# Context in two column halves, key projections around the row transposes, keys ahead of query rows in the opening of a gated cross-attention block

**Trace summary.** How to read it: one execution, slowest core, us unless ns; L and a number is a source line. 1 busy time by engine, 2 the same in 40 slices (tenths; PEclk the granted TensorE clock), 3 DMA queues, 4 the chain that set the end, 5 groups by cost and what they waited for, 6 DMA issues and landing times.

```text
span 270.6 us, 5400 instructions; the slowest of 8 cores (269.8 to 270.6 us)
## 1 busy us (share of the span) xinstructions
PE 262.2 (97%) x1993; PEld 184.3 (68%) x1993; DVE 207.6 (77%) x569; ACT 186.9 (69%) x370; POOL 120.1 (44%) x131
## 2 busy tenths in 40 slices
PE   7889989999999999999999999999999999999994
PEld 2478866676667766777676766766554799888882
DVE  6269999999978997997997899987210247657996
ACT  1265415676857867786686685798899768988880
POOL 7197379824912931850780642650240151002440
PEclk9999999999999999999999999999999999999999
DMA  5545757904005104202401600300320000072001
GB/s 131 115 104 107 158 115 166 183 16 116 1 2 159 65 0 140 84 4 75 152 0 26 198 2 1 90 0 0 91 80 0 2 0 0 5 201 110 1 2 39
DMA packets 8837, 18.56 MB, mean 69 GB/s; under 512 B 1791, under 2 KB 4576, under 8 KB 8810
## 3 DMA queue, kind: packets, MB, share of 16 engines
q1 hardware_dynamic: 8810, 18.21, 26.6%
HBM read 11.07 MB, written 2.18 MB: 49 GB/s over the span
## 4 chain that ended last, share of the span: by engine, by line
PE 90%; DVE 6%; issue 1%; ACT 1%; POOL 1%; DVEq 0%; POOLq 0%
PE ps_s L533 20%; PE ps_y L614 18%; PE ps_a L581 13%; PE ps_m L581 4%; DVE max_x L1095 4%; PE ps_a L719 3%; PE ps_m L786 3%; PE ps_a L723 3%; PE ps_a L720 3%; PE ps_s L752 2%; PE ps_s L749 2%; PE ps_s L750 2%; PE ps_s L671 2%; PE ps_a L587 2%; PE ps_y L617 1%
## 5 line engine op out<-in xcount | busy, mean ns | idle before, releaser
L1095 DVE TENSOR_REDUCE max_x<-ps_a 128x1 f32<-128x400 f32 (+1 forms) x190 | 99.7, 565 | 9.3 <-PE ps_a L581 8.8
L926 ACT ACTIVATE probs<-ps_s 128x512 f32<-128x512 f32 x154 | 81.7, 608 | 16.3 <-PE ps_s L533 15.8
L533 PE MATMUL ps_s<-q,kx 128*128 128x512 f32 x223 | 84.9, 412 | 0.0
L581 PE MATMUL ps_a<-kx,q 128*128 128x400 f32 (+1 forms) x190 | 65.8, 375 | 2.1 <-issue 1.9
L1400 POOL TENSOR_SCALAR q<-q_rows,head_mask 128x512 fp32r<-128x512 f32 (+1 forms) x32 | 47.0, 1489 | 10.2 <-DMA q_rows<-q_parts 10.2
L533 PEld LDWEIGHTS ps_s<-q,kx 128*128 128x128 f32 x223 | 41.6, 190 | 10.0 <-ACT probs L926 3.5
L581 PEld LDWEIGHTS ps_a<-kx,q 128*128 128x128 f32 x190 | 35.5, 188 | 13.5 <-issue 5.8
L926 ACT ACTIVATE k_parts<-ps_s 128x512 f32<-128x512 f32 x69 | 37.2, 607 | 5.1 <-PE ps_s L533 5.0
L1095 DVE TENSOR_REDUCE max_x<-ps_m 128x1 f32<-128x400 f32 (+1 forms) x66 | 37.3, 566 | 4.0 <-PE ps_m L581 3.6
L614 PE MATMUL ps_y<-probs,v 128*9 128x256 f32 (+1 forms) x576 | 37.6, 380 | 0.0
L1411 POOL TENSOR_SCALAR_AFFINE_SELECT probs<-probs 128x512 f32<-128x512 f32 x11 | 7.1, 662 | 58.0 <-ACT probs L926 58.0
(11 more groups left out here) (214 smaller groups left out, 411.4 us busy)
## 6 DMA issues: line engine op xcount, KB each, us to landing
ctx_in<-in_ffn_w SPq DMA_DIRECT2D x8, 512.0 KB, 4.1
kx<-k_rows SPq DMA_DIRECT2D x12, 232.1 KB, 3.3
kx<-k_parts SPq DMA_DIRECT2D x9, 232.1 KB, 4.5
k_rows<-up_lo SPq DMA_DIRECT2D x3, 512.0 KB, 9.4
q_rows<-q_parts SPq DMA_DIRECT2D x21, 64.0 KB, 2.5
q<-gate_rows SPq DMA_DIRECT2D x2, 512.0 KB, 6.7
probs<-gate_rows SPq DMA_DIRECT2D x2, 512.0 KB, 8.3
q<-shift_t SPq DMA_DIRECT2D x8, 64.0 KB
```

What stands on the lines that cost most here:

```text
L533: pe.matmul(out, chunk, rows, start=True, stop=True).then_inc(scores_ready, 1)
L581: mm = pe.matmul(out[:, 0:width], q_n[:, i, CROSS, qt * P:(qt + 1) * P], kx[:, g, k0:k0 + width], start=True, stop=True)
L926: act.activation(out, score_banks[score_bank(number)].rearrange("p (i n) -> p i n", n=width), ACT.Exp, scale=SCALE).then_inc(exp_done, 1)
L1095: nc.vector.tensor_reduce(out, src, AX_X, ALU.max).then_inc(unit_reduced, 1)
```

**Old kernel.**

| | us |
|---|---|
| time, median of 3 (lowest to highest) | 273.15 (272.55 to 273.47) |
| the profiled execution: time, span of its slowest core | 272.31, 270.6 |
| spans of the 8 cores | 269.8 to 270.6 |
| PE busy | 262.2 (97%) |
| DVE busy | 207.6 (77%) |
| ACT busy | 186.9 (69%) |
| POOL busy | 120.1 (44%) |
| granted TensorE clock, all cores | 0.997 to 1.0 |
| PE share of the chain that ended last | 90% (DVE 6%, issue 1%, ACT 1%, POOL 1%) |

**Reference program.**

```python
def attn(x, ctx):                       # x is already normalised, (2, 256, 128) on a core; ctx (2, 1601, 64)
    q, k, v = heads(x @ Wq + bq), heads(x @ Wk + bk), heads(x @ Wv + bv)
    att = einsum('bhqd,bhkd->bhqk', q, k) * scale, causal
    y = softmax(att) @ v
    qc, kc, vc = heads(x @ Wcq + bcq), heads(ctx @ Wck + bck), heads(ctx @ Wcv + bcv)
    attc = einsum('bhqd,bhkd->bhqk', qc, kc) * scale
    y = y + softmax(attc) @ vc
    return merge(y) @ Wp + bp
x = x + tanh(g_xattn) * attn(layernorm(x), ctx)
x = x + tanh(g_ffn) * experts(layernorm(x))     # router, best 2 of 8 experts, hidden 512
```

**Patch.**

`ctx_in` is cleared in its padding rows and loaded in two column halves: columns 0 to 1023 (cleared on VectorE) and 1024 to 1600 (cleared on GpSimd), with a semaphore for each. `wc` no longer waits for the clearing of `ctx_in`. On TensorE, 20 of 24 warm-up matmuls stay; the first key projection stands ahead of the transposes of the normalised rows, the second between them and the `cq` projection. ScalarE and VectorE take the key parts in that order. On SyncE the first 1024 keys go out ahead of the query rows, and the query rows send their rounded parts, which wait for `cq_hi` alone, ahead of the remainder. GpSimd's fill of masks and ones starts once the rows are normalised, where it was after the first key projection.

```diff
--- before.py
+++ after.py
@@ -28,7 +28,7 @@
 LOWEST = -3.0e38
 DMA = 16
 EARLY = 12
-WARM_UP = 24
+WARM_UP = 20
 WARM_FROM, AHEAD, WARM_LAST = 28, 3, 3
 CROSS, SELF = 0, 1
 
@@ -316,7 +316,8 @@
         idents_zero, idents_set, mask_set = sem("idents_zero"), sem("idents_set"), sem("mask_set")
         half_set, head_mask_set, ones_set, pads_set, v_ones_set = (
             sem("half_set"), sem("head_mask_set"), sem("ones_set"), sem("pads_set"), sem("v_ones_set"))
-        y_zeroed, rows_zeroed = sem("y_zeroed"), sem("rows_zeroed")
+        y_zeroed, rows_zeroed, tail_zeroed = sem("y_zeroed"), sem("rows_zeroed"), sem("tail_zeroed")
+        first_half_in = sem("first_half_in")
         gate_set, bp_gated_set, x_plus_set = sem("gate_set"), sem("bp_gated_set"), sem("x_plus_set")
         stats_done, joined_1, joined_2, eps_done = sem("stats_done"), sem("joined_1"), sem("joined_2"), sem("eps_done")
         rstd_done, xn_done, xnt_ps, xnt_done = sem("rstd_done"), sem("xn_done"), sem("xnt_ps"), sem("xnt_done")
@@ -407,7 +408,9 @@
 
                 b, g = divmod(n, GROUPS)
                 rows = slice(g * GROUP * D, (g + 1) * GROUP * D)
-                for a, part in enumerate(QUERY_PARTS):
+                for a, part in sorted(enumerate(QUERY_PARTS), key=lambda row: row[1]):
+                    if done is cross_rows_in:
+                        sp.wait_ge(*((cq_hi, 1) if part == 0 else (cq_lo, 1)))
                     sp.dma_start(q_rows[a:P:4, kinds, :].bitcast(F32), q_parts[rows, b, part, kinds, :].bitcast(F32)).then_inc(done, DMA)
 
             def load_queries(n):
@@ -438,18 +441,20 @@
 
             sp.dma_start(x_in[:, :, :], x.rearrange("b (t p) c -> p (b t) c", p=P)).then_inc(x_loaded, DMA)
             sp.dma_start(wa[:, :], w["wa"]).then_inc(wa_in, DMA)
+            sp.wait_ge(rows_zeroed, 1)
+            sp.dma_start(wc[0:CK, :], w["wc"]).then_inc(wc_in, DMA)
             sp.wait_ge(rows_zeroed, 2)
-            sp.dma_start(wc[0:CK, :], w["wc"]).then_inc(wc_in, DMA)
-            sp.dma_start(ctx_in[0:CK, :], ctx_t[0]).then_inc(ctx_loaded[0], DMA)
+            sp.dma_start(ctx_in[0:CK, 0:HALF], ctx_t[0][:, 0:HALF]).then_inc(first_half_in, DMA)
+            sp.wait_ge(tail_zeroed, 1)
+            sp.dma_start(ctx_in[0:CK, HALF:TC], ctx_t[0][:, HALF:TC]).then_inc(ctx_loaded[0], DMA)
             sp.dma_start(wb[:, :], w["wb"]).then_inc(wb_in, DMA)
             sp.dma_start(fb[:, :], w["fb"]).then_inc(fb_in, DMA)
             sp.wait_ge(ctx_zeroed, 1)
             sp.dma_start(ctx_of[1][0:CK, :], ctx_t[1]).then_inc(ctx_loaded[1], DMA)
-            sp.wait_ge(q_rows_zeroed, 1)
-            sp.wait_ge(cq_lo, 1)
-            load_query_rows(0, slice(CROSS, CROSS + 1), cross_rows_in)
             sp.wait_ge(ck_hi, HALF // 512)
             load_keys(0, slice(T, T + HALF), first_keys_in)
+            sp.wait_ge(q_rows_zeroed, 1)
+            load_query_rows(0, slice(CROSS, CROSS + 1), cross_rows_in)
             sp.wait_ge(ck_hi, NCK)
             load_keys(0, slice(T + HALF, KEYS), kx_in[0])
             sp.wait_ge(qk_lo, 1)
@@ -784,19 +789,22 @@
             pe.wait_ge(idents_zero, 3)
             for _ in range(WARM_UP):
                 pe.matmul(ps_m[:, :], mask_q[:, :], mask_q[:, :].unsqueeze(1).broadcast_to([P, 4, P]), start=True, stop=True)
+            pe.wait_ge(wc_in, DMA)
+            pe.wait_ge(first_half_in, DMA)
+            ck_job(0, 0, *s_bank[0])
             pe.wait_ge(idents_set, 2)
             pe.wait_ge(xn_done, 1)
             after_read("m", xnt_done, 1)
             for t in range(SUB):
                 mm = pe.transpose(ps_m[:, t * P:(t + 1) * P], xn[:, t, :], ident[:, :])
             mm.then_inc(xnt_ps, 1)
+            ck_job(0, 1, *s_bank[1])
             pe.wait_ge(xnt_done, 1)
             pe.wait_ge(wa_in, DMA)
             after_read(a_bank[1][0], cq_lo, 1)
             pe.matmul(a_bank[1][1], wcq, xn_t[:, :], start=True, stop=True).then_inc(cq_ps, 1)
-            pe.wait_ge(wc_in, DMA)
             pe.wait_ge(ctx_loaded[0], DMA)
-            for n in range(NCK):
+            for n in range(2, NCK):
                 ck_job(0, n, *(s_bank + a_bank)[n])
             qk_job(0, *a_bank[2])
             pe.wait_ge(wb_in, DMA)
@@ -1012,13 +1020,15 @@
                 act.activation(gates_t, ps_t[0:E, :], ACT.Copy).then_inc(gates_t_done, 1)
 
             s_bank, a_bank = [ps_s[:, n, :] for n in range(BANKS)], [ps_a[:, n, :] for n in range(BANKS)]
+            ck(0, s_bank[0])
             act.wait_ge(xnt_ps, 1)
             act.activation(xn_t[:, :], ps_m[:, :], ACT.Copy).then_inc(xnt_done, 1)
+            ck(1, s_bank[1])
             act.wait_ge(wa_in, DMA)
             act.wait_ge(cq_ps, 1)
             act.activation(q_parts[:, :, 0, CROSS, :], a_bank[1].rearrange("p (b n) -> p b n", n=T), ACT.Identity,
                            bias=bias[:, 2:3]).then_inc(cq_hi, 1)
-            for n in range(NCK):
+            for n in range(2, NCK):
                 ck(n, (s_bank + a_bank)[n])
             qk(a_bank[2])
             act.wait_ge(wb_in, DMA)
@@ -1258,7 +1268,7 @@
 
             s_bank, a_bank = [ps_s[:, n, :] for n in range(BANKS)], [ps_a[:, n, :] for n in range(BANKS)]
             nc.vector.memset(wc[LAST_ROWS, :], 0.0).then_inc(rows_zeroed, 1)
-            nc.vector.memset(ctx_in[LAST_ROWS, :], 0.0).then_inc(rows_zeroed, 1)
+            nc.vector.memset(ctx_in[LAST_ROWS, 0:HALF], 0.0).then_inc(rows_zeroed, 1)
             nc.vector.memset(ps_y[:, :, :], 0.0).then_inc(y_zeroed, 1)
             nc.vector.memset(q_rows[:, :, :].bitcast(F32), 0.0).then_inc(q_rows_zeroed, 1)
             nc.vector.memset(shift[:, :].bitcast(F32), 0.0).then_inc(shift_zeroed, 1)
@@ -1276,11 +1286,13 @@
                 a = nc.vector.tensor_scalar(xn[:, t, :], x_in[:, t, :], mean[:, t:t + 1], rstd[:, t:t + 1],
                                             ALU.subtract, ALU.mult)
             a.then_inc(xn_done, 1)
+            for n in range(2):
+                ck(n, s_bank[n])
             dve.wait_ge(wa_in, DMA)
             dve.wait_ge(cq_hi, 1)
             lo_part(q_parts[:, :, 1, CROSS, :], q_parts[:, :, 0, CROSS, :].bitcast(F32), a_bank[1].rearrange("p (b n) -> p b n", n=T),
                     bias[:, 2:3]).then_inc(cq_lo, 1)
-            for n in range(NCK):
+            for n in range(2, NCK):
                 ck(n, (s_bank + a_bank)[n])
             dve.wait_ge(head_mask_set, 3)
             dve.wait_ge(cross_rows_in, 3 * DMA)
@@ -1352,6 +1364,8 @@
                 nc.gpsimd.memset(m[:, :], 0.0).then_inc(idents_zero, 1)
             nc.gpsimd.memset(mask_q[:, :], 0.0).then_inc(idents_zero, 1)
             pool.wait_ge(idents_zero, 3)
+            nc.gpsimd.memset(ctx_in[LAST_ROWS, HALF:TC], 0.0).then_inc(tail_zeroed, 1)
+            pool.wait_ge(tail_zeroed, 1)
             for m in (ident, ident_b):
                 nc.gpsimd.affine_select(out=m[:, :], in_=m[:, :], compare_op=ALU.not_equal, fill=1.0, base=0,
                                         pattern=[[-1, P]], channel_multiplier=1).then_inc(idents_set, 1)
@@ -1367,7 +1381,7 @@
             pool.wait_ge(half_set, 1)
             pool.wait_ge(eps_done, 1)
             nc.gpsimd.tensor_tensor(rstd[:, :], var_eps[:, :], minus_half[:, :], ALU.pow).then_inc(rstd_done, 1)
-            pool.wait_ge(ck_ps, 1)
+            pool.wait_ge(xn_done, 1)
 
             nc.gpsimd.memset(own_mask[:, :], 0.0).then_inc(mask_set, 1)
             pool.wait_ge(mask_set, 1)
```

**Predicted.** VectorE's first-head-group maxima were taken to bound the opening, with TensorE busy behind. Idle time (0.97 us), earlier query rows (0.1 to 0.3 us) and a little from TensorE gave 1.1 to 1.6 us: 271.8 us, 270.9 to 272.9 us in 8 of 10.

**Effect.** Change in run time: +0.51%.

The change made the kernel slower: 274.22 us, median of 11 runs, against 272.94 us of the kernel before on the same chip, ratio 1.0051 with a 95% interval of 1.0031 to 1.0070. Forecast were 271.8 us.

The account below looks back on a forecast made before the run.

Parts of the forecast that it names:

- The frame of the prediction: Opening: acts only through VectorE's first-head-group maxima, from 19.88 us, ending in the softmax shift; gains there should reach the end.
- Keys ahead of query rows, so that VectorE no longer waits for them: SyncE's queue: keys leave near 11.75 us, not from 15.51 us, and land long before 19 us; 0.97 us idle gone.
- VectorE's four spreads of the query rows take 2.08 us, as before, and earlier own queries and keys do no harm: VectorE before the maxima: spreads keep 2.08 us, maxima start near 18.8 us; own queries and keys some 2 us earlier.
- The first key projection takes the room of four warm-up matmuls: TensorE's start: warm-up ends near 8.7 us, four matmuls less at about 0.21 us each; a 0.86 us projection fills it.
- The transposes of the normalised rows keep their place: TensorE after the first key projection: transposes start no later, and the second projection fills a wait for ScalarE's copy.
- A gain of 1.1 to 1.6 us from the queue and the idle time: Sum at the gate: 0.97 us idle, 0.1 to 0.3 us from query rows, a little where TensorE runs ahead.
- The rival named in the prediction: Opening: six issues and earlier GpSimd fills collide, query rows a microsecond late, maxima unmoved, 273.4 us; no separate chance given.

**Why the prediction was wrong.**

The prediction, 271.8 us, was too low by 2.4 us, and on the wrong side of the kernel before (272.94 us). The main cause: a fill on GpSimd, freed earlier by the change, ran beside four instructions of VectorE on which the opening waits and stretched them from 2.08 us to 3.5 us on all eight cores. With this fill alone moved away the kernel took 272.10 us, as long as the kernel before within the noise (ratio 0.9987), where the change as it stood took 0.51% more. The frame of the prediction held: VectorE's row maxima of the first head group end in a softmax shift that frees everything behind (the gate), and what the gate gains or loses mostly arrives at the end. The times of the parts ahead of it did not hold.

- **Keys ahead of query rows, so that VectorE no longer waits for them: right.** The key DMAs go out at 12.04 us on the slowest core instead of 15.51 us, and the 0.97 us of VectorE's idle time between its four spreads and the first maximum is gone.
- **VectorE's four spreads of the query rows take 2.08 us, as before, and earlier own queries and keys do no harm: wrong, and the main cause of the slowdown.** The spreads take 3.46 to 3.57 us on all eight cores. GpSimd's fill of the fourth group of `kx` with ones (1.68 us) used to start at 18.05 to 18.82 us, just as the spreads ended. GpSimd reaches it only after its work on the parts of the own queries and keys, and since TensorE computes these earlier after the change, the fill now starts at 16.6 to 18.05 us, while the spreads, held by SyncE's queue, start at 16.2 to 17.7 us: they overlap. On the slowest core one spread takes 337 ns at its shortest and 1811 ns at its longest, about a fill. With the fill alone moved ahead of GpSimd's wait for the own queries and keys the spreads took 2.0 to 2.1 us, the gate came 1.44 us earlier, and the ratio to the kernel before went from 1.0051 to 0.9987. The Trainium skill, page "SBUF — State Buffer", section "Who interferes with whom", says that VectorE and GpSimd share a pair of ports, that a `tensor_scalar` in a two-port mode takes it for a whole instruction, and that whoever is first blocks the other fully. The trace agrees: a `TENSOR_SCALAR` was held for about the length of the fill, and a `TENSOR_TENSOR` of VectorE beside a fill took its usual 0.68 us. In which mode they ran, no row shows. The 2.08 us were themselves no price of the spreads alone: in the kernel before they lay beside two `TENSOR_TENSOR` of GpSimd, and on one core of it, with 20 warm-up matmuls, where GpSimd stood idle beside all but the first, they took 1.30 us.
- **The first key projection takes the room of four warm-up matmuls: wrong on five of eight cores.** The sum took for granted that the first half of the context has landed by 8.7 us, since nothing before had waited for it; before, the first projection ran only from 10.95 us on, so it could not show when the data was there. TensorE waited for it on six cores, 0.49 to 1.44 us, and started at 9.49 us on the last of them. On one of the six the wait cost nothing; on five the gate came 0.5 to 1.5 us later than on the rest, most of it this wait (on two of them the warm-ups also ended late, near 8.5 us). The time is that of the slowest core. With the load of `wa` (193 KB) behind that half, the waits fell to one of 0.43 us and the latest gate from 40.20 to 39.29 us. The kernel gained 0.65 us by the ratios, which is at the edge of the noise.
- **The transposes of the normalised rows keep their place: only in part.** On every core a fill on GpSimd, which ran 0.64 us later than before, held a small `TENSOR_SCALAR` of the layer norm (0.41 to 1.19 us instead of 0.17 us), and the normalised rows came 0.3 us later. That was not in the sum, and no run tested it alone.
- **A gain of 1.1 to 1.6 us from the queue and the idle time: right in size for the gate, once the fill and the load of `wa` are moved.** With both moved, the gate came at 37.3 us on seven cores, 1.1 to 1.8 us ahead of the kernel before. On core 0, 0.97 us of this is the idle time, and about 0.6 us the query rows (16.23 us instead of 16.83 us), forecast as 0.1 to 0.3 us. The time was 271.85 us against 272.50 us of the kernel before on that chip, 0.65 us less. That it stands beside the forecast 271.8 us is chance: the forecast was 1.35 us under the time before.
- **The clock behind the opening was not in the sum.** A half-clock stretch of 3.4 us behind attention costs 0.9 us on the core that has it: two cores with gates at 38.73 and 38.76 us ended at 271.2 and 270.3 us. Cores with a mean clock under 0.9945, the sign of such a stretch, were 26% of the changed kernel's, and 5% and 14% of the kernel before's on two chips. In ten of eleven runs of the changed kernel the slowest core was one of them. Without them its slowest span would be 271.8 us instead of 272.4 us by our estimate, still about 1 us above the kernel before (270.7 and 270.9 us on two chips). The same estimate for the kernel with both moved is 269.25 us, 1.45 us under the kernel before; so this is where most of its missing gain went.

The sum for the slowest cores of the two profiles: a gate of 39.11 us before; 37.28 us with neither collision with that fill nor late context (1.83 us less); 38.73 us with the slow spreads (1.45 us more); 39.71 us with the late context (0.98 us more). So the gate came 0.60 us later. From the gate to the end it took 232.6 us instead of 231.5 us, 1.1 us more, with the half-clock stretch in it. Together 1.7 us, the difference of the spans, 270.6 and 272.3 us.

The rival named in the prediction, that fills on GpSimd and DMA issues collide with the spreads so that the maxima start where they did (273.4 us), had the right pair of engines and the right side, but another mechanism. It was told as query rows that land late by the collision. The rows took 1.9 us to land, as before. They came at 16.2 us on the three cores that the context did not delay, and at 16.7 to 17.7 us on the other five, held up by the late context; on all eight the instructions that read them were slow.

Open is what sets how often a core falls to half clock. The kernel before with 20 warm-ups shows 31% of such cores and gains nothing, the changed kernel with 24 still 27%, the kernel before with 29 only 10%. In the profiles the clock rises between 4.0 and 7.4 us after the start, on each core at its own moment (the start of its first clock record). In the kernel before, the four cores where it rises last, after 6.1 us, are those with the latest gates, as their warm-ups end late; in the changed kernel the arrival of data sets the start on most. That this loosened tie is the cause was argued, not shown. The Trainium skill, page "TensorE: Matmul & The Clock Gate", section "Part 1: The HAM clock gate", states that the gate's watching is free-running and does not start with the kernel; the spread of 4.0 to 7.4 us agrees.

Open too is a smaller loss. From the first gate to the third (that of the third head group) most cores take 38.75 us, but some take up to 39.60 us at full clock: two of eight in the profile before, two after, none with the fill alone moved, four with both moved, six in the kernel before with 20 warm-ups. What causes it was not looked into. In the profiled run with both moved it made the slowest core, whose mean clock was 1.000.

**What to carry to other kernels.**

Where a change lets one engine start earlier, list what the other engines will then be doing beside it: an in-order GpSimd with fills between two waits moves with whatever frees those waits, and a fill that cost nothing can land on VectorE's `tensor_scalar`. The time of an instruction in a profile has in it what its neighbour made it wait: look at what ran beside it before it goes into a sum (the four spreads took 1.30, 2.08 or 3.5 us). Before a transfer's consumer is moved forward, look for when the data lands and not for when it was last waited for. On eight cores, take the sum for the latest core and not for the profiled one.

**What the runs showed of the hardware.**

- A GpSimd fill of 128x1857 float32 (1.68 us) stretched VectorE's four `tensor_scalar` of 128x256 beside it from 2.1 us to 3.5 us. Two GpSimd `tensor_tensor` (0.74 to 0.79 us each) beside the same four make them slower too: 2.08 us in the kernel before, against 1.30 us where GpSimd was idle beside three of them. One alone takes 0.33 to 0.34 us, one beside a `tensor_tensor` about 0.8 us.
- A small one is held as long: VectorE's `tensor_scalar` of 128x4, 0.17 us otherwise, took 1.18 us beside a fill that ended at 6.25 us. VectorE's `tensor_tensor` with one input in PSUM took 0.68 us with and without a fill beside it.
- The same short loads landed at very different times on the eight cores of one run: the first half of the context was there by 7.85 us on core 5, while TensorE waited for it until 8.04 us on core 3 and until 9.49 us on core 4.
- Four warm-up matmuls less in the kernel before left its time as it was (ratio 0.9998, 0.9985 to 1.0012), and the share of cores with a mean clock under 0.9945 rose from 14% to 31% on that chip.
- The clock fell to half for 3.4 us late in the kernel on single cores, with TensorE busy 3.67 of the 4 us before; another core with the same 31 matmuls in that window kept the full clock.
